# Row attention of a decoder block: scores made a second time transposed, one exponential per key head, weighted sum on column tiles

**Profile.** The page is one execution under the profiler, slowest core; times in us unless marked ns, Lnnn a source line. Parts: engine busy times, 40 slices in busy tenths (PEclk is TensorE's granted clock), DMA queues, the critical chain, the costliest instruction groups (busy, mean ns, idle before and its releaser), DMA issues.

```text
span 277.3 us, 5091 instructions; the slowest of 8 cores (275.5 to 277.3 us)
## 1 busy us (share of the span) xinstructions
PE 237.6 (86%) x1612; PEld 206.1 (74%) x1612; DVE 198.0 (71%) x576; ACT 190.5 (69%) x538; POOL 164.5 (59%) x203
## 2 busy tenths in 40 slices
PE   2778988868798899999998763699999989999991
PEld 1355655756687788879886643599999989999991
DVE  0568885798765788898898698387777765555554
ACT  1179886238989999999999864257676556666620
POOL 3068001623669876885567044858888669888822
PEclk9989999999999999999999997579999999999998
DMA  4640920284004999324003001374666554660001
GB/s 106 137 151 0 251 57 0 56 222 103 0 5 116 265 314 302 116 117 77 2 0 64 14 1 40 81 201 128 177 175 174 169 171 132 193 181 11 2 0 38
DMA packets 11291, 30.14 MB, mean 109 GB/s; under 512 B 2561, under 2 KB 4482, under 8 KB 10626
## 3 DMA queue, kind: packets, MB, share of 16 engines
q1 hardware_dynamic: 9280, 19.53, 25.8%
q0 software_dynamic: 1440, 10.03, 13.3%
q10 hardware_dynamic: 546, 0.27, 0.4%
HBM read 31.66 MB, written 0.26 MB: 115 GB/s over the span
## 4 chain that ended last, share of the span: by engine, by line
PE 41%; ACT 27%; DVE 22%; issue 4%; POOL 4%; DMA 1%; POOLq 0%; ACTq 0%; DVEq 0%
PE bank L1587 7%; PE bank L1589 7%; PE bank L1588 7%; ACT sb_b_probs L937 6%; ACT sb_probs L269 4%; ACT sb_normed L910 4%; PE bank L1611 3%; PE bank L1613 3%; PE bank L1612 3%; ACT sb_normed L917 2%; ACT sb_pT_h L276 2%; ACT sb_qTb L927 2%; PE bank L1152 2%; DVE sb_b_st L985 2%; DVE sb_b_magic L646 2%
## 5 line engine op out<-in xcount | busy, mean ns | idle before, releaser
L1328 POOL TENSOR_TENSOR sb_e_wl<-sb_e_raw,sb_e_wh 128x768 fp32r<-128x768 f32 x40 | 74.3, 1866 | 19.4 <-ACT sb_e_wh L1348 17.2
L1587 PE MATMUL bank<-sb_x_h,sb_e_wh 128*128 128x256 f32 x160 | 46.1, 288 | 0.0
L1588 PE MATMUL bank<-sb_x_h,sb_e_wl 128*128 128x256 f32 x160 | 45.7, 286 | 0.0
L1589 PE MATMUL bank<-sb_x_l,sb_e_wh 128*128 128x256 f32 x160 | 45.7, 286 | 0.0
L1388 ACT ACTIVATE sb_e_hid_h<-bank 128x256 fp32r<-128x256 f32 x40 | 15.4, 386 | 31.2 <-DVE bank L1517 23.4
L1348 ACT ACTIVATE sb_e_wh<-sb_e_raw 128x768 fp32r<-128x768 f32 x40 | 33.3, 842 | 0.0
L1587 PEld LDWEIGHTS bank<-sb_x_h,sb_e_wh 128*128 128x128 f32 x160 | 31.4, 196 | 0.0
L1588 PEld LDWEIGHTS bank<-sb_x_h,sb_e_wl 128*128 128x128 f32 x160 | 31.2, 195 | 0.0
L1589 PEld LDWEIGHTS bank<-sb_x_l,sb_e_wh 128*128 128x128 f32 x160 | 31.2, 195 | 0.0
L863 POOL TENSOR_TENSOR sb_b_probs<-sb_b_probs,sb_b_precip 128x256 f32<-128x256 f32 x32 | 21.3, 685 | 10.5 <-DVE sb_b_precip L1012 10.0
L910 ACT ACTIVATE sb_normed<-bank,sb_b_nbias,sb_b_nrstd 128x128 f32<-128x128 f32 x64 | 25.1, 525 | 1.4 <-POOL sb_b_nbias L856 1.4
(11 more groups left out here) (207 smaller groups left out, 682.3 us busy)
## 6 DMA issues: line engine op xcount, KB each, us to landing
sb_e_raw<-w_tiles SPq DMA_DIRECT2D x40, 384.0 KB, 3.8
sb_w<-w_pairs POOLq DMA_DIRECT2D x4, 1536.0 KB, 9.8
sb_wc_raw<-wc_pairs SPq DMA_DIRECT2D x4, 512.0 KB, 5.2
sb_wp<-wproj_pairs POOLq DMA_DIRECT2D x4, 512.0 KB, 8.7
sb_sel<-sel POOLq DMA_DIRECT2D x1, 1536.0 KB, 8.9
sb_xT<-xT SPq DMA_DIRECT2D x1, 256.0 KB, 4.3
sb_w_o<-w_oT SPq DMA_DIRECT2D x1, 256.0 KB, 4.1
sb_xres<-x SPq DMA_DIRECT2D x1, 256.0 KB, 4.6
```

The source lines that it names most:

```text
L1328: pool.tensor_tensor(w_l[k][:], e.raw[t % RAWS][:], w_h[k][:].bitcast(F32), ALU.subtract).then_inc(w_ready, 1)
L1587: pe.matmul(bank[:, 0:NT], w_h[k][:, col], e.x_h[:, c, :], start=(c == 0), stop=False)
L1588: pe.matmul(bank[:, 0:NT], w_l[k][:, col], e.x_h[:, c, :], start=False, stop=False)
L1589: mm = pe.matmul(bank[:, 0:NT], w_h[k][:, col], e.x_l[:, c, :], start=False, stop=(c == KC - 1))
```

**Timings so far.**

| what | value |
|---|---|
| time, median of 3 runs | 279.61 us (279.1 to 279.9) |
| span of the profiled execution, core 5 | 277.3 us |
| its busy times: PE, DVE, ACT, POOL | 237.6, 198.0, 190.5, 164.5 us |
| first matmul of row scores starts | 15.25 us |
| transposes of the last weighted sum start | 50.58 us |
| residual of the second batch starts | 57.00 us |

**Task.**

```python
Q = (x @ Wq.T + bq).reshape(b, t, HQ, HD).transpose(0, 2, 1, 3)
K = (x @ Wk.T + bk).reshape(b, t, HKV, HD).transpose(0, 2, 1, 3)
V = (x @ Wv.T + bv).reshape(b, t, HKV, HD).transpose(0, 2, 1, 3)
Q, K = _rope(Q, K)
K = jnp.repeat(K, G, axis=1)
V = jnp.repeat(V, G, axis=1)
scores = jnp.einsum('bhqd,bhkd->bhqk', Q, K) / np.sqrt(HD).astype(np.float32)
w = jax.nn.softmax(scores, axis=-1)
attn = jnp.einsum('bhqk,bhkd->bhqd', w, V)
out = attn.transpose(0, 2, 1, 3).reshape(b, t, D)
return out @ Wo.T + bo
```

**Modification.** Work is now in four units: a batch and half of its key heads. As before, the plain scores of a unit are made in 4 matmuls (one for each query head of the group) and their negated maxima taken. The maximum is now written as a row into the stack of query terms, which is then transposed a second time; kbd has a row of ones against it. So one matmul per key head (shifted) gives scores less maximum with the keys on partitions, 128 keys by 4 x 128 queries, and one exponential of 128 x 512 makes the transposed probabilities, in f32. The weighted sum is one f32 matmul per key head, with 32 columns of v as weights and its own 32 partitions of the output bank. The output of each unit is turned and normalised by itself. The stacks are padded to 32 columns for each head; the first load of stage B's weights is issued earlier on GpSimd, before the split of the context.

```diff
-STACK = TERMS * HALF * HD
-PVW = HKV * HD + HKV
+ROWS = 32
...
-            A.gpsimd(pool, L.split_context)
+            A.gpsimd(pool, B.load_first, L.split_context)
             L.set_up_more(pool)
-            B.load_first(pool)
...
-            end_a = A.vector(dve, L.set_up)
+            end_a, amid = A.vector(dve, L.set_up)
             norm.moments(dve, stats, 0)
+            amid()
             L.first_norm(dve, 0)
...
-        def exps(b, n):
-            act.wait_ge(max_ready, 8 * b + n + 1)
-            if 8 * b + n >= 4:
-                act.wait_ge(pT_ready, 8 * b + n - 3)
-            for g in range(HALF):
-                ins = act.activation(probs[n % 4][:, g, :], bank_s[n % 2][:, g * P:(g + 1) * P], ACT.Exp, bias=smax[n % 2][:, g:g + 1])
-            ins.then_inc(p_ready, 1)
-
-        def high(b, n):
...
+        def keep_q2(u):
+            act.wait_ge(q2_turned, u + 1)
+            if u >= 2:
+                act.wait_ge(x_ready, HALF * (u - 1))
+            act.activation(qT2[u % 2][:].rearrange("p j t -> p (j t)"), bank_q2[:], ACT.Copy).then_inc(q2_kept, 1)
+
+        def exps(u, groups=range(HALF)):
+            if u >= 2:
+                act.wait_ge(pv_done, u - 1)
+            for g in groups:
+                act.wait_ge(x_ready, HALF * u + g + 1)
+                act.activation(probs[u % 2][:, g, :], bank_x[(HALF * u + g) % 3][:], ACT.Exp).then_inc(exp_done, 1)
...
+        load_tables()
+        stack_q()
+        keep_q1(0)
+        keep_q1(1)
+        keep_q2(0)
+        exps(0)
+        keep_q1(2)
+        keep_q2(1)
+        exps(1)
+        keep_oT(0)
+        keep_q1(3)
+        keep_q2(2)
+        keep_oT(1)
+        exps(2)
+        keep_q2(3)
+        exps(3, range(2))
+        keep_aT(0)
+        exps(3, range(2, HALF))
+        keep_oT(2)
         at_end(act)
-            keep_oT(NB - 1)
+        keep_oT(3)
...
-        def low(b, n):
...
+        def maxima(u, j):
+
+            n = half(u) * G + j
+            dve.wait_ge(s_ready, G * u + j + 1)
+            dve.tensor_reduce(q_stack[batch(u)][:, n * HALF:(n + 1) * HALF, TERMS * HD].bitcast(F32),
+                              bank_s[j % 2][:].rearrange("p (g k) -> p g k", g=HALF), AX_X, ALU.max, negate=True).then_inc(max_ready, 1)
...
+        normalise(0)
+        for j in range(G):
+            maxima(3, j)
+        normalise(1)
+        meanwhile(dve)
+        residual(0)
...
+        return end, lambda: normalise(2)
...
-        def turn_p(b, n):
...
+        def shifted(u, g):
+
+            n = HALF * u + g
+            if g == 0:
+                pe.wait_ge(q2_kept, u + 1)
...
+            pe.matmul(bank_x[n % 3][:], kbd[batch(u)][:, half(u), g, :], qT2[u % 2][:].rearrange("p j t -> p (j t)"),
+                      start=True, stop=True).then_inc(x_ready, 1)
...
-            pe.matmul(bank_o[0:PVW, :], wh, ph, start=(kv == 0), stop=False)
-            pe.matmul(bank_o[0:PVW, :], wh, pl, start=False, stop=False)
-            pe.matmul(bank_o[0:PVW, :], wl, ph, start=False, stop=(kv == HKV - 1)).then_inc(pv_done, 1)
...
+                mm = pe.matmul(bank_o[ROWS * g:ROWS * (g + 1), :], v[b][:, half(u) * HALF + g, :], probs[u % 2][:, g, :],
+                               start=True, stop=True)
+            mm.then_inc(pv_done, 1)
...
+        weigh(2)
+        shifted(3, 3)
+        out_product(0)
+        turn_o(2)
+        weigh(3)
+        keep_busy(bank_x[0], 2)
+        turn_o(3)
```

More of the change, by code:

```diff
@@ L34 @@
 HALF = HKV // 2
-STACK = TERMS * HALF * HD
-PVW = HKV * HD + HKV
+ROWS = 32
+assert HALF * ROWS == P and TERMS * HD < ROWS
 def ap_bcast(ap, axis, n):
@@ L201, in stage_a @@
     ones, b_row = sb("ones", [1, P], F32), sb("b_row", [1, QKV], F32)
-    rope, gmask = sb("rope", [P, 2, HD], F32), sb("gmask", [STACK, HALF], F32)
+    rope, gmask = sb("rope", [P, 2, HD], F32), sb("gmask", [P, HALF], F32)
     qkv = [sb(f"qkv{i}", [P, QKV], F32) for i in range(NB)]
     rot, cosd = sb("rot", [P, HEADS * HD], F32), sb("cosd", [P, HEADS * HD], F32)
[L206 to L213, removed]
+    q_stack = [sb(f"q_stack{i}", [P, 2 * G * HALF, ROWS], F32R) for i in range(NB)]
+    k_stack = [sb(f"k_stack{i}", [P, 2 * HALF, ROWS], F32R) for i in range(NB)]
+    qT1, qT2 = ([sb(f"qT_{n}{i}", [P, G, P], F32R) for i in range(2)] for n in ("plain", "shifted"))
+    kbd = [sb(f"kbd{i}", [P, 2, HALF, P], F32R) for i in range(NB)]
+    v = [sb(f"v{i}", [P, HKV, ROWS], F32) for i in range(NB)]
+    probs = [sb(f"probs{i}", [P, HALF, G * P], F32) for i in range(2)]
+    oT = [sb(f"oT{i}", [P, G, P], F32) for i in range(2)]
+    rsum, attn = sb("rsum", [P, HALF, G], F32), sb("attn", [P, HKV, G, HD], F32)
     aT = sb("aT", [P, KC, P], F32)
@@ L220, in stage_a, with terms @@
     rotated, stack_high, stacked = sem("rotated"), sem("stack_high"), sem("stacked")
[L221 to L224, removed]
+    turned, v_ready, pool_turn = sem("turned"), sem("v_ready"), sem("a_pool_turn")
+    kT_ready, k_spread = sem("kT_ready"), sem("k_spread")
+    q1_turned, q1_kept, q2_turned, q2_kept = (sem("a_" + n) for n in ("q1_turned", "q1_kept", "q2_turned", "q2_kept"))
+    s_ready, max_ready = sem("s_ready"), sem("a_max_ready")
+    x_ready, exp_done, pv_done = sem("a_x_ready"), sem("a_exp_done"), sem("pv_done")
     oT_kept, o_ready, attn_ready = sem("oT_kept"), sem("o_ready"), sem("attn_ready")
     aT_ready, aT_kept, y_ready, y_used = sem("aT_ready"), sem("aT_kept"), sem("y_ready"), sem("y_used")
-    WEIGH_SAME, WEIGH_NEXT = {4: (0,), 5: (1,), 6: (2,), 7: (3,)}, {0: (4, 5), 1: (6, 7)}
-    STACK_NEXT = {2: 0, 3: 1, 5: 2}
+    batch, half = lambda u: u // 2, lambda u: u % 2
+    def terms(stack, n):
+        return stack[:, :, n * HD:(n + 1) * HD]
     def sync(sp):
@@ L279, in keep_oT, with keep_q1 @@
[L279 to L283, removed]
+            act.activation(terms(q_stack[0], 0), rot_q, ACT.Copy)
+            act.activation(terms(q_stack[0], 1), rot_q, ACT.Copy).then_inc(stack_high, 1)
+        def keep_q1(u):
+            act.wait_ge(q1_turned, u + 1)
+            if u >= 2:
+                act.wait_ge(s_ready, G * (u - 1))
+            act.activation(qT1[u % 2][:].rearrange("p j t -> p (j t)"), bank_q1[u][:], ACT.Copy).then_inc(q1_kept, 1)
@@ L285, in keep_aT, with keep_oT @@
+        def keep_oT(u):
+            act.wait_ge(pv_done, u + 1)
+            if u >= 2:
+                act.wait_ge(o_ready, u - 1)
+            act.activation(oT[u % 2][:].rearrange("p j t -> p (j t)"), bank_o[:], ACT.Copy).then_inc(oT_kept, 1)
         def keep_aT(b):
@@ L322, in scalar, with gpsimd, keep_v @@
         return end
[L324 to L337, removed]
-            pool.wait_ge(qkv_used, b + 1)
[L339 to L344, removed]
+    ZEROS = 3 * NB + 2 * NB
+    def gpsimd(pool, load, meanwhile):
+        for i in range(NB):
+            pool.memset(q_stack[i][:].bitcast(F32), 0.0).then_inc(zeroed, 1)
+            pool.memset(k_stack[i][:].bitcast(F32), 0.0).then_inc(zeroed, 1)
+            pool.memset(v[i][:], 0.0).then_inc(zeroed, 1)
+        pool.wait_ge(zeroed, 3 * NB)
+        for i in range(NB):
+            pool.memset(k_stack[i][:, :, TERMS * HD:TERMS * HD + 1].bitcast(F32), 1.0).then_inc(zeroed, 1)
+            pool.memset(v[i][:, :, HD:HD + 1], 1.0).then_inc(zeroed, 1)
+        pool.wait_ge(zeroed, ZEROS)
+        def keep_v(b):
+            pool.wait_ge(qkv_used, b + 1)
+            pool.tensor_copy(v[b][:, :, 0:HD], qkv[b][:, D + HKV * HD:QKV].rearrange("p (g d) -> p g d", g=HKV)).then_inc(v_ready, 1)
         def turn(b):
@@ L358, in turn @@
             pool.tensor_tensor(rot[:], rot[:], cosd[:], ALU.add).then_inc(rotated, 1)
-            pool.wait_ge(stackT_ready, 3 * b)
             pool.wait_ge(rotated, b + 1)
             pool.sem_inc(pool_turn, 1)
[L362 to L365, removed]
+            pool.tensor_copy(terms(k_stack[b], 0), rot_k)
+            pool.tensor_copy(terms(k_stack[b], 2), rot_k)
+            pool.tensor_copy(terms(q_stack[b], 0), rot_q)
+            pool.tensor_copy(terms(q_stack[b], 1), rot_q).then_inc(stack_high, 1)
             pool.wait_ge(stack_high, b + 1)
-            pool.tensor_tensor(q_stack[:, :, 2, :], rot_q, q_stack[:, :, 0, :].bitcast(F32), ALU.subtract)
-            pool.tensor_tensor(k_stack[:, :, 1, :], rot_k, k_stack[:, :, 0, :].bitcast(F32), ALU.subtract).then_inc(stacked, 1)
+            pool.tensor_tensor(terms(k_stack[b], 1), rot_k, terms(k_stack[b], 0).bitcast(F32), ALU.subtract)
+            pool.tensor_tensor(terms(q_stack[b], 2), rot_q, terms(q_stack[b], 0).bitcast(F32), ALU.subtract).then_inc(stacked, 1)
         pool.wait_ge(tables_loaded, 16)
         for b in range(NB):
-            split_v(b)
+            keep_v(b)
             if b >= 1:
                 turn(b)
+        load(pool)
         meanwhile(pool)
@@ L425, in normalise @@
-        def normalise(b):
-            dve.wait_ge(o_ready, b + 1)
-            o3 = bank_y[:, 0:G * PVW].rearrange("p (j c) -> p j c", j=G)
```

(260 more changed lines are left out.)

85 lines of the change are left out of this document (19 added, 66 removed).

**Outcome.** The kernel needs nearly the same time, 0.29% more.

The changed kernel takes 280.24 us (median of 20 runs, 278.88 to 281.64), the kernel before 279.59 us (20 runs). The ratio is 1.0029, 95% interval 1.0017 to 1.0042: slower by 0.3%, where 8.4 us of gain were forecast. Ratios here leave disturbed runs out; a median beside one may hold such a run. Differences between two kernels are worked out from their ratios, times 279.6 us.

A forecast was written before the change was run, and what follows sets the result against it. Stage A was taken as bound by ScalarE and each step's round trip. Less work there brings the last turn 11 to 12 us earlier, of which 8 to 9 survive: 279.6 less 8.4 is 271.2 us, range 267.5 to 277.5.

The forecast's parts named there:

- Prices of the instructions: Stage A: 16 exponentials of 128x512 take about 10 us; ScalarE needs some 17 us, VectorE some 16.
- The column tiles overlap: Stage A's weighted sum: a unit's four column tiles overlap, so a sum takes about 1 us.
- The first exponential 4 us later: Stage A: a unit waits for all its maxima before its second turn, delaying the first exponential about 4 us.
- After that the units overlap: Stage A after the first exponential: units overlap, putting the output's last turn at 38 to 40 us, not 50.58.
- The lower clock: Stage A gaps: a spell of lower clock with column tiles one behind the other, ending at 281 us; chance of slower 0.09.
- serial column tiles: Stage A's weighted sum: tiles run one behind the other, 3.4 us of TensorE per unit; about 278 us without lower clock.
- Not all of the gain survives: From stage A to stage L's rounding: of 11 to 12 us, 8 to 9 remain; rounding starts at about 43.5 us.
- Nothing later takes it back: After stage L's rounding starts: stages B and C keep their work, so the 8 to 9 us gain stays.

The follow-up runs named there:

- all three edits: Changed kernel plus new queue order, early table load and fillers (one instead of four ahead of the first turns of q): 274.23 us, ratio 0.9791 to the kernel before.

**Why the prediction was wrong.**

The main cause of the outcome: the change took away work of ScalarE and VectorE, but made of each unit (a batch and half of its key heads) one long chain over three engines (plain scores, four maxima, the second transpose of the queries with the maximum among them, its copy, scores less maximum, exponentials, sum). The written order of the queues let these chains run almost one after another, a late table load put their start back, and in the waits TensorE's clock fell to half. From the first scores to the residual of the first batch the kernel before took 29.6 us on cores at full clock, the changed order of work 26.5. So 3.1 us were won, where the forecast amounts to 7 to 8 (residual at about 37.5 instead of 45.23 us). The changed kernel itself took 29.3 us for it in the mean of the cores, 2.8 us of it for the half clock, and began 1.0 us later (15.5 for 14.5): its residual came at 44.7 us, where it had been 44.4.

With the order of the queues changed and the table load put early again, and no arithmetic changed, the kernel took 274.65 us, ratio 0.9816 (0.9796 to 0.9837) to the kernel before, where the change as made has 1.0029: 6.0 of the 9.2 us between the forecast (271.2) and 1.0029 x 279.59 = 280.4. The two edits shortened the same stretch to 24.6 us at full clock, and they brought the clock of 12 to 22 us back from 0.68 to 0.95. How the 6.0 us of the whole kernel divide between waits and clock no run isolated.

Point by point:

- Prices of the instructions: right. The 128x512 exponentials were put at 0.63 us and took 600 ns; ScalarE's work in stage A (row attention) was put at 17 us, VectorE's at 16, and over the whole span the engines lost 13.0 and 9.9 us of busy time.
- The column tiles overlap: right. The likeliest case had about 1 us for a unit's sum; the chain has 0.99 us at full clock, where four f32 matmuls in a row had been put at 2.8 to 3.4 us, an estimate from wider matmuls of the kernel before; no run had the tiles in a row. This agrees with the Trainium skill, "TensorE: Matmul & The Clock Gate", section "Measured speedup vs the span model", in which three column tiles of 32 columns, 512 wide, ran 2.38 times as fast as in a row.
- The first exponential 4 us later: right for what it counted, the longer way from scores to exponential. On cores at full clock the exponential starts 5.05 us after the first scores with the table load early, where it was 1.23: 3.8 us more. In the changed kernel itself it came 5.8 us later in the mean of the cores (21.6 for 15.8), as the first scores were 1.0 us late and the half clock took the rest. The 4.5 us between the two slowest cores (21.24 for 16.78) are near the forecast by luck.
- "After that the units overlap": this is the step that failed most. The forecast added up busy times and took the largest. The starts of the shifted scores (scores less maximum) of the four units are 20.70, 26.13, 32.02 and 39.51 us, 5.4 to 7.5 us apart, where ScalarE's work for a unit is 4.2 us. Full clock hardly helps: with fillers (extra matmuls whose result nobody reads) they are 5.4 to 7.2 us apart. Four steps of the kernel before took about 7.3 us (16.8 to 46.1 us for sixteen), so only about 1 us was won per unit, against the 4 us of late start. The forecast had no term for what stands in front of a unit's steps in the queues: VectorE waited 3.99 us for the transposed output of the first unit, with scores of the fourth ready. The last turn (transpose) of the output came at 48.3 us, not at 38 to 40, and rounding in stage L at 51.5, not 43.5 (mean of the cores 50.8). With the order alone changed the kernel took 277.29 us, 3.6 us less; at full clock the new order is worth 1.9 us of the stretch (24.6 for 26.5).
- Not in the forecast at all: ScalarE's load of its function table. A second wait in front of ScalarE's first function moved it from 3.2 to 11.6 us, into the chain. With that wait moved to VectorE the first scores came 1.5 us sooner and the kernel took 1.5 us less (ratio 0.9976, 0.9948 to 1.0004, for 1.0029).
- The lower clock: forecast only with serial column tiles, and it came without them. The granted clock from 12 to 22 us fell from 0.94 to 0.68 in the mean of the cores, and on some cores it was at half from 38 to 44 us. Fillers alone gave back 3.9 us, about as much as the new order alone (3.6), so by size the clock was no smaller part of the loss than the waits; on top of the other two edits they gave 0.7 us, within the intervals. The idle stretches of TensorE are one loss with two faces: the waiting, and the slower matmuls that follow. Of the two the waiting comes first, since moving the table load, which adds no matmul, brought the clock back to 0.96. The measured time lies close to the 281 us that the forecast gave for column tiles in a row with a spell of lower clock; that is chance, as the tiles overlap.
- "Not all of the gain survives": right in kind. The last turn came 2.3 us sooner (48.3 for 50.6), rounding in stage L (the norm and rounding behind row attention) only 0.7 us (51.46 for 52.15), as the residual of the first batch is 2.9 us ahead of the last turn (1 to 2 forecast), where it was 5.4 us.
- "Nothing later takes it back": missed by a little. In the mean of the cores rounding came 0.5 us sooner than before (50.8 for 51.3), the first norm of stage B 0.6 us later (65.4 for 64.8); TensorE's clock from 56 to 62 us, where stage B begins, was 0.74 for 0.90. With six more fillers just ahead of it alone, the kernel's time was not told apart (ratio 1.0015 for 1.0029).

Still open are the last 2.6 us to the forecast (273.8 us by the ratio with all three edits). In that kernel VectorE still waits 2.0, 1.7 and 1.5 us for scores of units 2 and 3 and ScalarE 2.2 us for shifted scores. Whether a further order removes these waits, or the return of the maximum into the operand sets them, no run isolated. Fillers have a price as well: on cores at full clock the stretch is 25.1 us with all three edits and 24.6 without the fillers.

**What to carry to other kernels.**

When a change shortens the work of the busiest engine but lengthens the chain of one unit, the largest sum of busy times is only a lower bound: write out, for each in-order queue, what stands in front of the first instruction of the next unit's chain, since one output step placed too early held back four maxima here. Look in the trace at where the table load has gone whenever a wait is added ahead of ScalarE's first function. If fillers for the clock help, look first for the idle stretch that they cover. To part waits from clock, compare a stretch of work on cores that kept the full clock: here such cores of one kernel agreed to 0.05 us.

**What was not expected of the hardware.**

A wait more in front of the first function moved the automatic table load by 8.4 us; two waits before it put it behind both, one wait left it at 3.2 us (all as the traces show; other placements were not tried).

The clock fell after a small gap: in the changed kernel TensorE stood still for 1.47 us ahead of the first turns of q, and on all eight cores its clock was at half within the next microseconds (0.50 in at least one 2 us window from 14 to 20 us). With the table load early that gap is gone, and six of eight cores stayed at 1.00 from 12 to 22 us. Over all kernels, 23 of the 24 cores that had this gap fell below a mean of 0.90 from 12 to 22 us, and 5 of the 24 with the early table load; of the kernel before, whose turns of q follow without the gap, 3 of 8 did. So the gap goes with the fall but is neither needed for it nor always enough. How long the half clock lasted differed by core, which spread the residual of one program over 2.7 us (43.1 to 45.9 us) on cores that do the same work; with fillers the spread was 0.8 us, and nearly all of that stood already in the first scores. Eight matmul records of 32 columns and 512 width, two for each of four f32 matmuls, took 1.06 us together at full clock and 1.94 us at half.
